# Where the attention's division is computed, how far its first passes run ahead, and who issues its low rows

**Trace summary.** The page is one execution under the profiler, slowest core; times in us unless marked ns, Lnnn a source line. Parts: engine busy times, 40 slices in busy tenths (PEclk is TensorE's granted clock), DMA queues, the critical chain, the costliest instruction groups (busy, mean ns, idle before and its releaser), DMA issues. The chain is left out here.

```text
span 2335.0 us, 31554 instructions; the slowest of 8 cores (2310.0 to 2335.0 us)
## 1 busy us (share of the span) xinstructions
PE 1986.7 (85%) x10917; PEld 1202.8 (52%) x11010; DVE 1556.2 (67%) x3292; ACT 1014.1 (43%) x1550; POOL 807.8 (35%) x892
## 2 busy tenths in 40 slices
PE   6899748999999999997755999999949999537868
PEld 5788621222222222222645888888837777412256
DVE  5897637899999999993672454545427775436633
ACT  3454514677777777776531222212123221106720
POOL 3457864232321111100262242424245442156310
PEclk9999956899999999999777999999959999758979
DMA  4024652122311211201542010100040000243110
GB/s 122 1 71 118 179 134 79 56 58 68 86 33 37 74 33 41 52 10 42 167 146 86 21 42 22 36 27 28 7 132 23 28 19 10 73 121 103 50 48 9
DMA packets 116722, 145.47 MB, mean 62 GB/s; under 512 B 22516, under 2 KB 91380, under 8 KB 115926
## 3 DMA queue, kind: packets, MB, share of 16 engines
q1 hardware_dynamic: 91254, 105.08, 15.5%
q0 software_dynamic: 23584, 36.80, 5.5%
q10 hardware_dynamic: 1728, 1.57, 0.2%
HBM read 94.02 MB, written 49.03 MB: 61 GB/s over the span
## 5 line engine op out<-in xcount | busy, mean ns | idle before, releaser
L1221 DVE TENSOR_REDUCE f_fa_pm<-f_fa_ring 128x1 f32<-128x512 f32 x1152 | 731.9, 683 | 78.0 <-PE f_fa_ring L1300 68.3
L1191 ACT ACTIVATE f_fa_probs<-f_fa_score 128x1024 f32<-128x1024 f32 (+1 forms) x640 | 566.0, 937 | 326.6 <-PE f_fa_score L1320 325.8
L1300 PE MATMUL f_fa_ring<-f_fa_ks,f_fa_qs 64*128 64x512 bf16 x1152 | 276.1, 406 | 63.1 <-DMA f_fa_qs<-ffn_qk 56.0
L1320 PE MATMUL f_fa_score<-f_fa_qs,f_fa_ks 98*128 98x512 bf16 (+1 forms) x1059 | 301.4, 390 | 29.1 <-DMA f_fa_qs<-f_fa_neg 14.5
L1333 PE MATMUL f_fa_acc<-f_fa_probs,f_fa_va 128*32 128x512 f32 (+1 forms) x2560 | 319.9, 572 | 3.2 <-ACT f_fa_probs L1191 1.0
L1300 PEld LDWEIGHTS f_fa_ring<-f_fa_ks,f_fa_qs 64*128 64x128 bf16 x1152 | 66.7, 93 | 397.3 <-DVE f_fa_pm L1221 278.0
L1134 POOL COPY f_fa_va<-f_fa_values 128x256 f32<-128x256 f32 x40 | 15.9, 397 | 506.9 <-PE f_fa_acc L1333 481.9
L1320 PEld LDWEIGHTS f_fa_score<-f_fa_qs,f_fa_ks 98*128 98x128 bf16 (+1 forms) x1152 | 90.6, 98 | 176.3 <-issue 77.8
L1873 POOL TENSOR_TENSOR fe_hl<-fe_v,fe_hh 128x384 fp32r<-128x384 f32 x88 | 88.9, 1017 | 104.1 <-ACT fe_hh L1912 103.9
L1954 DVE SCALAR_TENSOR_TENSOR fe_acc<-fe_ex,fe_row,fe_acc 128x256 f32<-128x256 f32 x132 | 63.9, 484 | 86.7 <-PE fe_ex L2029 83.3
L2721 POOL TENSOR_TENSOR ra_prod<-ra_q 128x1024 f32<-128x1024 f32 x32 | 72.9, 2278 | 99.4 <-ACT ra_q L2762 98.9
(11 more groups left out here) (448 smaller groups left out, 4439.9 us busy)
## 6 DMA issues: line engine op xcount, KB each, us to landing
ffn_qk<-fr_parts SPq DMA_DIRECT2D x96, 128.0 KB, 2.4
f_fa_ks<-ffn_qk SPq DMA_DIRECT2D x80, 128.0 KB
f_fa_raw<-w POOLq DMA_DIRECT2D x20, 512.0 KB, 5.8
fe_row<-sorted_rows SPq DMA_DIRECT2D x11, 780.0 KB, 4.5
f_fa_qs<-ffn_qk SPq DMA_DIRECT2D x128, 64.0 KB
f_fa_ks<-ffn_qk POOLq DMA_DIRECT2D x160, 32.0 KB, 3.2
f_fa_values<-ffn_values SPq DMA_DIRECT2D x5, 1024.0 KB, 11.9
fr_x<-x SPq DMA_DIRECT2D x8, 512.0 KB, 10.0
```

The source lines that it names most:

```text
L1191: nc.scalar.activation(probs[(2 * k + h) % 4][:, :], score[h][:, :], ACT.Exp, scale=SCALE).then_inc(exp_done, 1)
L1221: nc.vector.tensor_reduce(pm[:, j % 2, j // 4, j // 2 % 2:j // 2 % 2 + 1], bank(x)[:, :], AX.X, ALU.max).then_inc(ring_read, 1)
L1300: nc.tensor.matmul(bank(x)[:, :], qs[u % NB][rows, h, p * P:(p + 1) * P], ks[u % NB][rows, h, half * G:(half + 1) * G], start=True, stop=T ...
L1320: mm = nc.tensor.matmul(score[h][:, q:q + G], ks[u % NB][rows, h, k * P:(k + 1) * P], qs[u % NB][rows, h, q:q + G], start=True, stop=True)
```

**Old kernel.**

| | before |
|---|---|
| median of 3 runs (lowest to highest) | 2333.11 us (2326.48 to 2427.74) |
| the profiled execution, and its span in the trace | 2336.79 us, 2335.0 us |
| cores, shortest to longest span | 2310.0 to 2335.0 us |
| granted TensorE clock, mean by core | 0.909 to 0.919 |
| PE busy | 1986.7 us, 85% of the span |
| DVE busy | 1556.2 us, 67% |
| ACT busy | 1014.1 us, 43% |
| POOL busy | 807.8 us, 35% |

**Reference program.**

```python
q = (src @ Wq).reshape(Bb, Tt, H, DH).transpose(0, 2, 1, 3)
k = (src @ Wk_c @ Wk).reshape(Bb, Tt, H, DH).transpose(0, 2, 1, 3)
v = (src @ Wv_c @ Wv).reshape(Bb, Tt, H, DH).transpose(0, 2, 1, 3)
...
attn = jnp.einsum('bhqd,bhkd->bhqk', q, k) / np.sqrt(DH).astype(np.float32)
attn = jax.nn.softmax(attn, axis=-1)          # Tt = 1024 keys, DH = 16
sa = jnp.einsum('bhqk,bhkd->bhqd', attn, v)   # H = 16 heads
```

**Change tried.** The result of a unit, all but the last, is no longer divided by DVE in its ring bank at step 2. ACT copies it from the bank to SBUF after the exponentials of step 3, and POOL takes the reciprocal (a power of -1) and multiplies. So the bank of a result is let go by ACT, and PE's wait for it goes by `turned_ready`; the counts of `ring_read` leave these places out (`dve_reads`). In the last attention LEAD is 5 where it was 3. The low row of the maxima is issued by ACT in the last attention, and for unit 0 of the first; the high row stays with SP.

```diff
--- before.py
+++ after.py
@@ -978,7 +978,7 @@
     NB, NV = 5, min(units // 8, 2)
 
     FIRSTS = 4 * QT
-    PER_STEP, LEAD = FIRSTS // KT, 3
+    PER_STEP, LEAD = FIRSTS // KT, 3 if query_tokens == T else 5
 
     MAIN, REST, ROWS, MAXIMA = (0, 64), (64, 32), ((0, 98), (0, 128)), (96, 0)
     SCALE = 1.0 / DH ** 0.5
@@ -996,6 +996,7 @@
         neg = sb("neg", [2 * QT, 2, P], BF16)
         osb, ident = sb("osb", [P, HQ]), sb("ident", [P, P])
         rsum = sb("rsum", [P, JT * 4])
+        turned, minus_one = sb("turned", [P, HQ]), sb("minus_one", [P, JT * 4])
         ring = [ps(f"ring{i}", [P, G]) for i in range(3)]
         score = [ps(f"score{i}", [P, query_tokens]) for i in range(2)]
         acc = ps("acc", [P, HQ])
@@ -1008,6 +1009,7 @@
         mx_ready, neg_ready = sem("mx_ready"), sem("neg_ready")
         score_made, exp_done, pv_done = sem("score_made"), sem("exp_done"), sem("pv_done")
         osb_ready, out_chain, heads_out = sem("osb_ready"), sem("out_chain"), sem("heads_out")
+        turned_ready, one_set, divided = sem("turned_ready"), sem("one_set"), sem("divided")
 
 
         raw = [sb(f"raw{i}", [P, 1024]) for i in range(2)]
@@ -1046,6 +1048,15 @@
 
         def bank(x):
             return ring[place[x] % 3]
+
+        def by_act(x):
+            return x[0] == "result" and x[1] < units - 1
+
+        def dve_reads(n):
+            return n - sum(by_act(x) for x in order[:n])
+
+        def shared_rows(u):
+            return u == 0 or query_tokens < T
 
         @block.sync
         def _(sp):
@@ -1071,18 +1082,24 @@
                 sp.dma_start(V[:, b % NV], v_d[b * T:(b + 1) * T].rearrange("(k p) c -> p k c", p=P)).then_inc(v_in[b % NV], 16)
 
             def max_rows(u):
-                for part in range(2):
-                    if part == 0:
-                        sp.wait_ge(neg_ready, u + 1)
-                    else:
-                        sp.wait_ge(ring_read, place["maxima", u] + 1)
+                sp.wait_ge(neg_ready, u + 1)
+                for h in range(2):
+                    at = MAXIMA[h]
+                    sp.dma_start(qs[u % NB][at:at + 1, h], neg[h * QT:(h + 1) * QT, 0]).then_inc(rows_in[u % NB], 16)
+                if not shared_rows(u):
+                    sp.wait_ge(ring_read, dve_reads(place["maxima", u] + 1))
                     for h in range(2):
-                        at = MAXIMA[h] + part
-                        sp.dma_start(qs[u % NB][at:at + 1, h], neg[h * QT:(h + 1) * QT, part]).then_inc(rows_in[u % NB], 16)
+                        at = MAXIMA[h] + 1
+                        sp.dma_start(qs[u % NB][at:at + 1, h], neg[h * QT:(h + 1) * QT, 1]).then_inc(rows_in[u % NB], 16)
 
             def store(b):
 
-                sp.wait_ge(ring_read, place["result", 8 * b + 7] + 1)
+                last = 8 * b + 7
+                if last < units - 1:
+                    sp.wait_ge(divided, 3 * (last + 1))
+                else:
+                    sp.wait_ge(divided, 3 * last)
+                    sp.wait_ge(ring_read, dve_reads(place["result", last] + 1))
                 sp.dma_start(heads_d[b * T:b * T + query_tokens].rearrange("(k p) c -> p k c", p=P),
                              V[:, b % NV, 0:QT, :]).then_inc(heads_out, 16)
 
@@ -1170,6 +1187,23 @@
                     pool.wait_ge(split_lo, n + 1)
                     load_piece(n + 2)
 
+            def divide(u):
+
+                pool.wait_ge(turned_ready, u + 1)
+                pool.wait_ge(va_ready, u + 1)
+                out = turned[:, :].rearrange("p (j s c) -> p j s c", j=JT, s=4)
+                nc.gpsimd.tensor_tensor(rsum[:, :].rearrange("p (j s) -> p j s", s=4), out[:, :, :, DH],
+                                        minus_one[:, :].rearrange("p (j s) -> p j s", s=4), ALU.pow).then_inc(divided, 1)
+                pool.wait_ge(divided, 3 * u + 1)
+                inv = rsum[:, :].rearrange("p (j h q) -> p j h q", j=JT, h=2)
+                for q in range(2):
+                    dst = V[:, u // 8 % NV, q * JT:(q + 1) * JT, u % 8 * 32:(u % 8 + 1) * 32].rearrange("p k (h d) -> p k h d", h=2)
+                    nc.gpsimd.tensor_tensor(dst, out[:, :, q::2, 0:DH],
+                                            inv[:, :, :, q:q + 1].broadcast_to([P, JT, 2, DH]), ALU.mult).then_inc(divided, 1)
+                    pool.wait_ge(divided, 3 * u + 2 + q)
+
+            nc.gpsimd.memset(minus_one[:, :], -1.0).then_inc(one_set, 1)
+            pool.wait_ge(one_set, 1)
             for u in range(units):
                 if u and u + NB - 1 < units:
                     values(u + NB - 1)
@@ -1177,6 +1211,8 @@
                 for k in range(KT):
                     for n in pieces_of(u, k):
                         split_piece(n)
+                    if k == 3 and u:
+                        divide(u - 1)
             pool.wait_ge(split_lo, len(pieces))
 
         @block.scalar
@@ -1198,11 +1234,29 @@
                     act.wait_ge(ring_made, place["result", u - 1] + 1)
                 nc.scalar.copy(osb[:, :], acc[:, :]).then_inc(osb_ready, 1)
 
+            def take_turned(u):
+                x = ("result", u)
+                act.wait_ge(ring_made, place[x] + 1)
+                if u:
+                    act.wait_ge(divided, 3 * u)
+                nc.scalar.copy(turned[:, :], bank(x)[:, 0:HQ]).then_inc(turned_ready, 1)
+
+            def low_rows(u):
+                act.wait_ge(ring_read, dve_reads(place["maxima", u] + 1))
+                for h in range(2):
+                    at = MAXIMA[h] + 1
+                    act.dma_start(qs[u % NB][at:at + 1, h], neg[h * QT:(h + 1) * QT, 1]).then_inc(rows_in[u % NB], 16)
+
+            low_rows(0)
             for u in range(units):
                 for k in range(KT):
                     exps(u, k)
+                    if k == KT - LEAD + 1 and u + 1 < units and shared_rows(u + 1):
+                        low_rows(u + 1)
                     if k == 0 and u:
                         take_result(u - 1)
+                    if k == 3 and u:
+                        take_turned(u - 1)
                     for n in pieces_of(u, k):
 
                         act.wait_ge(raw_in[n % 2], (n // 2 + 1) * 16)
@@ -1224,7 +1278,7 @@
             def largest(u):
 
                 last = place["first", u, FIRSTS - 1]
-                dve.wait_ge(ring_read, last + 1)
+                dve.wait_ge(ring_read, dve_reads(last + 1))
                 nc.vector.tensor_reduce(mx[:, :].rearrange("p (h q) -> p h q", h=2), pm[:, :, :, :], AX.X,
                                         ALU.max).then_inc(mx_ready, 1)
                 dve.wait_ge(mx_ready, u + 1)
@@ -1242,10 +1296,11 @@
 
             def divide(u):
                 x = ("result", u)
-                link = Chain(dve, out_chain, u, 2)
+                link = Chain(dve, out_chain, 0, 2)
                 dve.wait_ge(ring_made, place[x] + 1)
 
-                dve.wait_ge(ring_read, place[x])
+                dve.wait_ge(divided, 3 * u)
+                dve.wait_ge(ring_read, dve_reads(place[x]))
                 out = bank(x)[:, 0:HQ].rearrange("p (j s c) -> p j s c", j=JT, s=4)
                 link(nc.vector.reciprocal(rsum[:, :].rearrange("p (j s) -> p j s", s=4), out[:, :, :, DH]))
                 inv = rsum[:, :].rearrange("p (j h q) -> p j h q", j=JT, h=2)
@@ -1269,8 +1324,6 @@
                 for k in range(KT):
                     for x in firsts(u, k):
                         reduce_first(x)
-                    if k == 2 and u:
-                        divide(u - 1)
                     if u + 1 < units:
                         if k == KT - LEAD - 1:
                             largest(u + 1)
@@ -1285,7 +1338,11 @@
             def free(x):
 
                 if place[x] >= 3:
-                    pe.wait_ge(ring_read, place[x] - 2)
+                    taken = order[place[x] - 3]
+                    if by_act(taken):
+                        pe.wait_ge(turned_ready, taken[1] + 1)
+                    else:
+                        pe.wait_ge(ring_read, dve_reads(place[x] - 2))
 
             def first_pass(x):
                 _, u, j = x
```

**Predicted.** The prediction took DVE to set the pace in the first attention, with PE almost as full and the change adding to PE's path. It summed 2333 + 52 (first attention) - 6 (last attention) = 2379 us, range 2345 to 2398 us.

**After the run.** Run time went up by 3.9%.

| | before | after |
|---|---|---|
| median of 10 runs (lowest to highest) | 2331.81 us (2325.32 to 2485.33) | 2422.21 us (2418.2 to 2559.33) |
| ratio to before, 95% interval | | 1.0392 (1.0377 to 1.0407) |
| span of the profiled execution | 2335.0 us | 2421.4 us |

The kernel is 3.9% slower, about 91 us; the forecast was 2379 us, at most 2398.

What follows compares the result with a forecast made beforehand.

Steps and rivals of the forecast that it cites:

- DVE sets the pace and PE is almost as full: First attention: 572 reductions in 400 us, 22.4 us per unit of 32, only 4.6 us idle; PE has little room.
- the 1.1 us taken from DVE: First attention: division and its wait for the turned result leave DVE, some 1.1 us a unit, not all coming back.
- PE stands 2.2 us in every unit of the first attention for ScalarE's copy: First attention, step 3: third first pass can't start before 706.5, against 704.31 before; DVE, with two banks left, runs dry.
- Net 1.6 to 1.9 us in each of 30 units: +48 to +57 us, +52: First attention: the 2.2 us stop less some 0.4 us PE lost near the division and perhaps 0.2 at the maxima.
- the lead of five steps takes 12 us off the last attention: Last attention: scores wait 21.5 us, much at unit starts for rows of the maxima; five steps remove about 12.
- the wait for ScalarE's copy costs about 1 us in six units of the last attention: Last attention: the same wait for the copy, with half the columns, gives back about 1 us in six units.
- -12 and +6: Last attention: about 12 us off by the longer lead, about 1 us back in six units; net -6 us.
- POOL's division is off the path: The division moved to POOL adds no term to the forecast sum.

Runs made afterwards that it cites:

- a stop of 1.60 us in each unit: Kernel before, division on DVE, plus one PE wait for both exponentials of step 3 before its third first pass, in 30 units: ratio 1.0185 (1.0151 to 1.022).
- one of 1.08 us: Full change, but in step 3 PE does the products of step 2 ahead of the third first pass: ratio 1.0232 (1.021 to 1.0254).

**Why the kernel became slower, and what the prediction missed.**

The main cause: PE stands once in each unit of the first attention. The turned result sits in one of three ring banks, and ScalarE empties it only behind the two exponentials of step 3; so the third first pass of that step waits, 2.08 us in each unit, and DVE, which reduces what the first passes make, runs dry. Behind nearly every such stop the granted clock fell to about half for some 3.5 us. A unit took 25.60 us where it had taken 22.42 us; the first attention grew by 85 of the 86 us between the two profiled executions. With ScalarE's copy put ahead of those exponentials, and everything else left as it was, the kernel took 0.996 of the time before.

The two parts of it. With PE kept busy multiplying zeros during the stop, the granted clock stayed at 1.00 and a unit took 24.20 us. So 24.20 - 22.42 = 1.78 us a unit are the stop itself, 53 us in 30 units, and 25.60 - 24.20 = 1.40 us a unit, 42 us, are the lower clock. The slow kernel shows the second part by itself too: on five of its eight cores the first two to five units took 24.20 us, with the clock at 1.00 behind stops of the same 2.08 us. By the times of whole kernels the parts are 1.0235 and a further 0.0157 of the time before, 55 and 37 us. The 95 us by units are more than the 85 by which the stage grew in the profiles, because the profiled core of the kernel before had a slow start of its own: its first two units took 25.77 and 23.75 us, and its first division came at least 3 us later than on the six cores that started at full speed.

DVE's time closes the sum (this is bookkeeping, not a further test). Its idle time before the reductions, taken by unit (its 400 us hold reductions / 32 units), was 0.26 us before, 4.54 us after, 3.08 us with the zeros and 0.94 us with the copy put first. Without the division, which took 1.12 us, a unit holds 22.42 - 0.26 - 1.12 = 21.04 us of DVE's own; adding the idle times gives 25.58, 24.12 and 21.98 us, against 25.60, 24.20 and 22.05 us measured.

The prediction, point by point:

- That DVE sets the pace and PE is almost as full: right. With the stop gone, only 0.37 us a unit of the 1.1 us taken from DVE came back; DVE now waited 0.94 us a unit, most of it for PE.
- That PE stands 2.2 us in every unit of the first attention for ScalarE's copy, and that DVE runs dry: right, 2.08 us measured.
- "Net 1.6 to 1.9 us in each of 30 units: +48 to +57 us, +52": this is the step that failed. The net loss was 3.18 us a unit. The 1.6 to 1.9 us were what the stop costs at the full clock, 1.78 us measured; the forecast had PE go on after the stop as fast as before it, so the 1.40 us a unit of the lower clock, 42 us, stood nowhere in it. In the trace before, the granted clock is 1.00 throughout the middle of this stage, but PE never stood that long there, and the 1.07 us of its eight products could not be carried over to a PE that stops. Behind one of the stops the clock fell to 0.55 over 3.5 us, 1.2 GHz for nearly all of them, where it had been 2.4 GHz ahead of the stop.
- The Trainium skill, "TensorE: Matmul & The Clock Gate", section "HAM oscillation — how this bites in real kernels", tells of a kernel whose PE waits some 3 to 5 us for a transfer in every tile, and starts each next tile at the lower clock. On the profiled core this trace shows the same repetition, 1.40 us lost at each of 30 stops, though its stops are shorter, 2.08 us; on core 0 the first four such stops cost no clock.
- That the lead of five steps takes 12 us off the last attention: too much in any case. With the lead and the low rows changed and the division left to DVE, the kernel took 0.9993 (0.9975 to 1.001) of the time before. The idle time of the scores was read as time that would be won: 21.5 us, of which the profile puts 10.1 us, in two waits, down to the transfer of the maxima. It shrank by 5.5 us on the profiled cores, and the exponentials of that stage spanned 111.3 us where they had spanned 112.1 us, as means of the eight cores.
- That the wait for ScalarE's copy costs about 1 us in six units of the last attention: the kernel after shows 3.6 us in five units. Beside the division the lead is worth something there. With the division moved and the lead left at three, the exponentials of the last attention span 116.5 us as the mean of the eight cores, against 112.1 us before and 112.0 us with the whole change. So the lead gave back there the 4.4 us that the division had cost; the forecast had -12 and +6, and the sum came to nothing. In whole times this hardly shows: 1.0412 (1.0391 to 1.0433) without the lead and the shared rows, 1.0392 (1.0377 to 1.0407) with them.
- That POOL's division is off the path: right. With the copy first it was all there, a power of 2.93 us and two products a unit, and DVE's reductions took the 684 ns that they took without it.

Another expectation failed after the forecast: that a microsecond of products moved ahead of the wait would bring back that microsecond. With them moved the kernel took 1.0232 (1.021 to 1.0254) of the time before, the same as keeping PE busy with zeros (1.0235): the clock was mostly spared, but DVE still idled 2.15 us, and after it PE waited for DVE. Both engines are nearly full here, and the lost time is that of the one that was starved.

**What to carry to other kernels.**

When the reader of a shared ring bank is changed, look up in the new reader's program order what it does before it comes to the bank: its place in that order, not its 0.6 us of work, made this 91 us. In a stage where an engine has no slack, price a new stop twice: by the idle time of the engine that it starves, and, for PE, by a slower stretch behind it, as 1.4 us here behind nearly every stop of 2.08 us. Moving one call in ScalarE's order turned a ratio of 1.039 into 0.996; filling the stop or reordering PE's work only mended the clock.

**What was not expected of the hardware.**

- PE's clock fell behind nearly every stop of 2.08 us (all 30 on the profiled core; not behind the first two to five on five other cores). With a stop of 1.60 us in each unit it fell in 29 of 232 units of the eight cores, and with one of 1.08 us, and 0.57 us more soon after it, in 23 of 232. So a mean clock of 0.99 in the last two did not mean that it never fell, and the length of the stop alone did not decide it; what else does stays open. Multiplying zeros during the stop, which left 0.22 us of it, kept it at 1.00.
- When the clock fell it cost about the same each time: 1.40 us a unit with the stop of 2.08 us, 1.58 us with that of 1.60 us.
- A power on POOL took 2.94 us for 16 columns and 1.67 us for 8. DVE's reciprocal of the same 16 columns took 0.26 us before the change.
